# Attention stage: values of eight heads weighed together, twice a batch

**Profile.** The page is one execution under the profiler, slowest core; times in us unless marked ns, Lnnn a source line. Parts: engine busy times, 40 slices in busy tenths (PEclk is TensorE's granted clock), DMA queues, the critical chain, the costliest instruction groups (busy, mean ns, idle before and its releaser), DMA issues. The chain is left out here.

```text
span 1193.3 us, 28140 instructions
## 1 busy us (share of the span) xinstructions
PE 1101.8 (92%) x9260; PEld 937.0 (79%) x9261; DVE 892.2 (75%) x2048; ACT 700.7 (59%) x1585; POOL 428.2 (36%) x557
## 2 busy tenths in 40 slices
PE   5868888799999799999999978999899999999998
PEld 1335666689898677777776658999899999999998
DVE  5858999666676688888988738868676676676676
ACT  1377887465564276666675655546655555555553
POOL 1237887631310211110112002777222232231775
PEclk8978999999999799999999898989999999999999
DMA  9246552100002445454462205788544544554675
GB/s 322 85 157 233 191 187 72 55 1 0 0 0 53 104 98 132 85 118 99 93 121 62 55 3 196 275 294 295 178 160 164 170 162 164 167 166 152 201 246 164
DMA packets 97574, 163.51 MB, mean 137 GB/s; under 512 B 12048, under 2 KB 72228, under 8 KB 95172
## 3 DMA queue, kind: packets, MB, share of 16 engines
q1 hardware_dynamic: 87652, 135.05, 38.5%
q0 software_dynamic: 9104, 26.49, 6.5%
q10 hardware_dynamic: 720, 0.71, 0.2%
HBM read 102.47 MB, written 33.69 MB: 114 GB/s over the span
## 5 line engine op out<-in xcount | busy, mean ns | idle before, releaser
L1793 DVE TENSOR_REDUCE c_mx<-d_bank 128x2 f32<-128x512 f32 x256 | 164.3, 685 | 18.8 <-PE d_bank L1945 18.5
L1708 ACT ACTIVATE c_probs<-c_t 128x512 f32<-128x512 f32 x248 | 134.7, 598 | 26.7 <-PE c_t L1971 25.9
L2926 ACT ACTIVATE d_g_full<-d_bank,d_e_bias 128x256 f32<-128x256 f32 x156 | 77.8, 499 | 107.7 <-PE d_bank L34 107.7
L32 PE MATMUL d_bank<-de_zt_hi,d_e_hi 128*128 128x256 f32 x312 | 90.9, 291 | 0.0
L33 PE MATMUL d_bank<-de_zt_lo,d_e_hi 128*128 128x256 f32 x312 | 87.9, 282 | 0.0
L34 PE MATMUL d_bank<-d_w_hi,d_g_lo 128*128 x312 | 87.8, 281 | 0.0
L33 PE MATMUL d_bank<-d_w_lo,d_g_hi 128*128 x312 | 87.8, 281 | 0.0
L32 PE MATMUL d_bank<-d_w_hi,d_g_hi 128*128 x312 | 87.8, 281 | 0.0
L34 PE MATMUL d_bank<-de_zt_hi,d_e_lo 128*128 128x256 f32 x312 | 87.3, 280 | 0.0
L1641 POOL CAST c_ct_hi<-c_c_raw 128x512 fp32r<-128x512 f32 x15 | 9.2, 612 | 210.7 <-PE c_misc L34 210.7
L3086 POOL DMA_INDIRECT d_w_lo<-d_y_rows,d_pos x64 | 65.9, 1029 | 36.9 <-DMA d_y_rows<-de_ys 17.7
(11 more groups left out here) (432 smaller groups left out, 3849.5 us busy)
## 6 DMA issues: line engine op xcount, KB each, us to landing
d_e_raw<-in_w SPq DMA_DIRECT2D x39, 514.0 KB, 3.7
a_mb<-a_maxima SPq DMA_DIRECT2D x16, 1024.0 KB, 7.2
d_w_hi<-d_zt_kept SPq DMA_DIRECT2D x26, 512.0 KB, 4.9
d_y_rows<-de_ys SPq DMA_DIRECT2D x39, 256.0 KB, 2.1
d_z_in<-d_z_rows POOLq DMA_DIRECT2D x37, 256.0 KB, 4.1
c_kt<-c_k_hi SPq DMA_DIRECT2D x64, 128.0 KB, 3.1
c_qt<-c_q_hi SPq DMA_DIRECT2D x64, 128.0 KB, 3.8
d_zt_kept<-d_w_hi SPq DMA_DIRECT2D x20, 256.0 KB, 3.4
```

The source lines that it names most:

```text
L32: tensor.matmul(out, lhs_hi, rhs_hi, start=start, stop=False)
L1708: act.activation(probs[h % PR][:], t_bank(n, p, k), ACT.Exp).then_inc(exp_done, 1)
L1793: dve.tensor_reduce(mx[n % 2][:, :, k, p:p + 1], s_ps[h % SB], AX.X, ALU.max).then_inc(max_done, 1)
L2926: act.activation(g_full[:, m, :], hid[m][:, 0:TOK], ACT.Gelu, bias=bias[u][:, m:m + 1]).then_inc(gelu_full, 1)
```

**Timings so far.**

| what | value |
|---|---|
| time, median of 3 | 1196.12 us (1195.76 to 1199.69) |
| the profiled execution's own time | 1194.9 us |
| its span | 1193.3 us |
| PE busy | 1101.8 us, 92% |
| DVE busy | 892.2 us, 75% |
| ACT busy | 700.7 us, 59% |
| POOL busy | 428.2 us, 36% |
| 510 to 550 us: PE, DVE, ACT busy | 39.91, 35.32, 27.23 us of 40 |
| 510 to 550 us: granted clock of PE | 1.00 |

**Reference program.**

```python
def _L1_xattn_ref(query, key_value, Wq, Wkv, Wc):
    HIDDEN = 256
    NUM_HEADS = 16
    HEAD_DIM = HIDDEN // NUM_HEADS
    ...
    q = query @ Wq
    kv = key_value @ Wkv
    k, v = (kv[..., :H], kv[..., H:])
    ...
    scale = hd ** (-0.5)
    scores = jnp.einsum('bhsd,bhtd->bhst', q * scale, k)
    probs = jax.nn.softmax(scores, axis=-1)
    y = jnp.einsum('bhst,bhtd->bhsd', probs, v)
    y = y.transpose(0, 2, 1, 3).reshape(B, S, H)
    return y @ Wc
```

**Patch.** The values are weighed for eight heads at once, after slot 4 (heads 0 to 7) and after slot 1 of the next batch (heads 8 to 15); their copy from PSUM is one instruction of twice the size. Twelve instead of eight buffers hold exponentials. In the last batch heads 8 to 11 keep slot 6. The projection of values is made in two halves, in slots 2 and 3, instead of whole in slot 3. The matrix of maxima that is transposed is padded with zeros from 32 columns to 128. The rest of the order stays.

```diff
+    EARLY, LATE = tuple(range(QUADS // 2)), tuple(range(QUADS // 2, QUADS))
-    PR = 8
+    PR = 12
+    MW = P // (2 * PAIRS * 2)
...
-        m_tok = sb("m_tok", [P, J, 2, 2, PAIRS], F32R)
+        m_tok = sb("m_tok", [P, J, MW, 2, 2, PAIRS], F32R)
...
+            pool.memset(m_tok[:, :, 1:].bitcast(F32), 0.0).then_inc(built, 1)
...
-            def keep_outputs(n, g):
-                act.wait_ge(pv_done, n * H + QUAD * (g + 1))
-                after(act, o_turned, 2 * (n - 1) + g // 2 + 1)
-                act.activation(ot[:, g, :], o_ps[:, g % 2, :], ACT.Copy).then_inc(ot_done, 1)
+            def keep_outputs(n, groups):
+                first, last = groups[0], groups[-1] + 1
+                act.wait_ge(pv_done, n * H + QUAD * last)
+                after(act, o_turned, 2 * (n - 1) + first // 2 + 1)
+                act.activation(ot[:, first:last, :], o_ps[:, first % 2:first % 2 + last - first, :], ACT.Copy).then_inc(ot_done, last - first)
...
                     if s == 1 and n >= 1:
-                        keep_outputs(n - 1, QUADS - 1)
+                        keep_outputs(n - 1, LATE)
...
-                    if s in (2, 4, 6):
-                        keep_outputs(n, s // 2 - 1)
+                    if s == 4:
+                        keep_outputs(n, EARLY)
+                    if s == 6 and n == B - 1:
+                        keep_outputs(n, LATE[:1])
...
-            def project_v(n):
+            def project_v(n, blocks):
                 pe.wait_ge(q_lo_done, n + 1)
-                for j in range(J):
+                for j in blocks:
...
-                mm.then_inc(v_done, 1)
+                if blocks[-1] == J - 1:
+                    mm.then_inc(v_done, 1)
...
                 for j in range(J):
-                    mm = pe.transpose(even_bank(n)[0:2 * H, 0, j * P:(j + 1) * P],
-                                      m_tok[:, j].rearrange("p k r h -> p (k r h)").bitcast(F32), ident[:])
+                    mm = pe.transpose(even_bank(n)[:, 0, j * P:(j + 1) * P],
+                                      m_tok[:, j].rearrange("p w k r h -> p (w k r h)").bitcast(F32), ident[:])
...
-            def weigh_values(n, g):
-                pe.wait_ge(exp_done, n * H + QUAD * (g + 1))
-                after(pe, ot_done, QUADS * n + g - 1)
-                if g == 0:
+            def weigh_values(n, groups):
+                pe.wait_ge(exp_done, n * H + QUAD * (groups[-1] + 1))
+                after(pe, ot_done, QUADS * n + groups[0])
+                if groups[0] == 0:
                     pe.wait_ge(va_done, n + 1)
...
-                    if s == 3 and n + 2 < B:
-                        project_v(n + 2)
+                    if s in (2, 3) and n + 2 < B:
+                        project_v(n + 2, (s - 2,))
...
-                    if s in (2, 4, 6):
-                        weigh_values(n, s // 2 - 1)
+                    if s == 4:
+                        weigh_values(n, EARLY)
+                    if s == 6 and n == B - 1:
+                        weigh_values(n, LATE[:1])
                     if s == 1 and n >= 1:
-                        weigh_values(n - 1, QUADS - 1)
+                        weigh_values(n - 1, LATE)
```

More of the change, by code:

```diff
@@ L1752, in _ @@
                         split_k(n + 3)
-            keep_outputs(B - 1, QUADS - 1)
+            keep_outputs(B - 1, LATE[1:])
             routed_hi(0)
@@ L1797, in split_max @@
                 after(dve, m_turned, n)
-                dve.tensor_tensor(m_tok[:, :, :, 0, :], mx[n % 2][:], mx[n % 2][:], ALU.max).then_inc(m_hi_done, 1)
+                dve.tensor_tensor(m_tok[:, :, 0, :, 0, :], mx[n % 2][:], mx[n % 2][:], ALU.max).then_inc(m_hi_done, 1)
                 dve.wait_ge(m_hi_done, n + 1)
-                dve.tensor_tensor(m_tok[:, :, :, 1, :], mx[n % 2][:], m_tok[:, :, :, 0, :], ALU.subtract).then_inc(m_tok_done, 1)
+                dve.tensor_tensor(m_tok[:, :, 0, :, 1, :], mx[n % 2][:], m_tok[:, :, 0, :, 0, :], ALU.subtract).then_inc(m_tok_done, 1)
             def divide(n, half):
@@ L1950, in turn_max @@
             def turn_max(n):
+                if n == 0:
+                    pe.wait_ge(built, R + 1)
                 pe.wait_ge(m_tok_done, n + 1)
@@ L1973, in shifted_scores @@
                             mm.then_inc(t_done, 1)
-            def weigh_values(n, g):
-                pe.wait_ge(exp_done, n * H + QUAD * (g + 1))
-                after(pe, ot_done, QUADS * n + g - 1)
-                if g == 0:
+            def weigh_values(n, groups):
+                pe.wait_ge(exp_done, n * H + QUAD * (groups[-1] + 1))
+                after(pe, ot_done, QUADS * n + groups[0])
+                if groups[0] == 0:
                     pe.wait_ge(va_done, n + 1)
[L1980 to L1986, removed]
+                for g in groups:
+                    for j in range(J):
+                        for i in range(QUAD):
+                            h = QUAD * g + i
+                            mm = pe.matmul(o_ps[OSLOT * i:OSLOT * (i + 1), g % 2, :], va[n % R][:, j, h, :],
+                                           probs[(n * H + h) % PR][:, j, :], start=(j == 0), stop=(j == J - 1))
+                            if j == J - 1:
+                                mm.then_inc(pv_done, 1)
             def turn_outputs(n, half):
@@ L2044, in _ @@
             scores(0, 1)
-            project_v(0)
+            project_v(0, range(J))
             scores(0, 2)
@@ L2050, in _ @@
             scores(0, 4)
-            project_v(1)
+            project_v(1, range(J))
             scores(0, 5)
@@ L2087, in _ @@
                         turn_outputs(n, 0)
-                    if s in (2, 4, 6):
-                        weigh_values(n, s // 2 - 1)
+                    if s == 4:
+                        weigh_values(n, EARLY)
+                    if s == 6 and n == B - 1:
+                        weigh_values(n, LATE[:1])
                     if s == 1 and n >= 1:
-                        weigh_values(n - 1, QUADS - 1)
+                        weigh_values(n - 1, LATE)
             routed_turn(0)
-            weigh_values(B - 1, QUADS - 1)
+            weigh_values(B - 1, LATE[1:])
             routed_turn(1)
```

**Effect.** Change in run time: +0.7%.

The changed kernel takes 1205.77 us (median of 36 runs), the kernel before 1196.47 us (median of 36 runs beside them). The ratio of the two, taken from runs made side by side, is 1.007, 95% interval 1.0059 to 1.0081: slower, by 8.4 us at that ratio. The profiled execution has a span of 1203.0 us, against 1193.3.

A forecast was written before the change was run, and what follows sets the result against it. PE, never idle, was taken as the bound, with slot 7's projection held by VectorE's division. Stretches of 5.8 and 13.1 us made 18.9 a batch; 4.5 us over 13 batches plus perhaps 0.7 led to 1201 us, range 1190 to 1213.

The forecast's parts named there:

- the waiting stretch: Slot 5 to slot 7's projection of keys, which waits for VectorE's division: shrinks by about 0.2 us to 5.8, not by 1.0.
- the rest of the batch: Projection of keys to the next slot 5: 12.50 us plus 1.00, minus 0.3, minus 0.2, plus about 0.1, giving 13.1.
- a merger: Weighing two groups of four heads together drops array shape changes between them: an estimated 0.15 us saved for each of two.
- Slots 1 and 4: Slots that ended on exponentials before the change: some 0.2 us of PE time saved there.
- the outputs' turn in slot 2: The second outputs' turn waits for the larger copy: plus about 0.1 us a batch.
- the 0.35: Growth of each steady batch, to 18.9 us; over some 13 batches 4.5 us.
- The halved projection and the padded transpose: Halving the values' projection and padding the maxima: claimed neutral.
- the last two batches: There slot 0 waits for maxima to be placed: adds perhaps 0.7 us.
- a lower clock as a way up: A new wait of about 1 us in each batch lowers the granted clock, making the kernel slower; no separate chance given.

**Why the prediction was right, and where its size was off.**

**The main cause.** Slower, because the values of heads 8 to 11 were taken out of slot 6. They cost PE 1.00 us there, and that time was free: a little later PE's projection of keys in slot 7 has to wait for VectorE to finish addition, norm, maxima and division, an unbroken sequence that ended 5.68 us after slot 5 before the change and 5.57 after. PE started the projection 6.01 us after slot 5 before, 5.72 after, so a full us of work taken out brought it forward by only 0.3 us, and by 0.2 against the kernel with the group put back; the moved group was paid again in slot 1, which grew by 0.8 us. A batch went from 18.54 to 18.90 us. With that group alone put back into slot 6, and all else of the change kept, the wait is gone, a batch takes 18.16 us and the kernel 1196.21 us against 1198.58 before: slower turns into 0.25% faster (interval 0.06 to 0.45%). Set against that kernel, the changed one saves 0.87 us in slot 6, gives 0.69 back in slot 7 (0.45 of it in front of the projection, the rest on the way, 0.17 us of it a wait of weight loads for VectorE's maxima), and pays 0.94 more in slots 1 and 2. With the early heads parted again and the late eight kept together, a batch took 19.29 us: merging the late heads costs about 0.75 us a batch, merging the early ones saves 0.38.

**The forecast of the waiting stretch** was 5.8 us from slot 5 to the projection, where PE's own work, 6.01 us less the group's 1.00, would allow 5.0. Measured 5.72. Moving the norm out of VectorE's sequence drew it to 5.22, which shows that the sequence set it.

**The forecast of the rest of the batch** was 13.1 us, from 12.50. Measured 18.90 - 5.72 = 13.18. Its terms: for a merger 0.15 us was an estimate with no row behind it; measured, it saves 0.13 us (32 instructions in 1.87 us, against twice 1.00). Slots 1 and 4, which had taken 1.73 and 1.79 us and ended on exponentials, take 2.54 each, so 1.00 us of added work each came out as about 0.8 with the merger's saving in it, where the forecast makes 0.75; the outputs' turn in slot 2 waits 0.17 us for the larger copy, where 0.1 was said. The two stretches of the forecast add up to 18.9, which is 0.4 us over its own 18.51 and not the 0.35 that it went on with; measured 0.36, so that slip did no harm. What the sum had too small is the early merger: it saved 0.38 us a batch, 0.25 in slot 4 as forecast and another 0.11 to 0.13 in slot 5, whose cause is open.

The Trainium skill, page "TensorEngine Tiling (Array Packing)", section "Key Properties", says that a change of tiling mode drains TensorE; the trace agrees as far as the 0.13 us of a merger go: such a change costs something, but little.

**The halved projection and the padded transpose** were called neutral. Put alone into the kernel before they left a batch at 18.53 us, and the kernel's ratio of 1.0018 has 1 in its interval.

**That PE cannot pass the waiting projection** is the order of its instructions: nothing of slot 0 starts before 524.67 in the trace after. The Trainium skill, page "PSUM — Partial Sum Buffer", section "Engine vs sequencer instructions", states that matmuls start and complete in program order; the trace agrees.

**The term that was mis-sized is the last two batches.** The prediction added "perhaps 0.7" us for them, and reached 1201; the measured ratio means 8.4 us, or 1205. In the traces, one of each kernel, the steady stretch of eleven batches gives 4.0 us (203.9 to 207.9), as forecast. But from slot 0 of the fourteenth batch to slot 0 of the last it is 38.67 instead of 37.01 us, and from there to the last product of values 17.84 instead of 15.98: 3.5 us together. There PE waits at slot 0 for the maxima's placement, longer than before since slot 6 is shorter (2.50 against 1.58 us idle), so emptying slot 6 saves nothing. Soon after, the granted clock in the trace after is half (stretch, its length, busy times of PE, weight loads, DVE, ACT and POOL, then the clock):

```profile
681.23:685.96 4.73, 4.73 (x42) 2.31 (x42) 1.87 (x3) 1.08 (x2) 0.00 (x0) 0.50 0.00 0
...
701.14:705.44 4.30, 4.29 (x36) 1.89 (x36) 0.00 (x0) 0.93 (x2) 0.00 (x0) 0.50 0.00 0
```

The late group of eight falls whole into each of these stretches and takes 3.57 us from start to start instead of 1.87. Before, heads 8 to 11 stood in slot 6, ahead of the wait and at the full clock (1.00 us), and only heads 12 to 15 stood behind it (1.87 us at the half clock). The trace of the kernel before has, at the first of these waits:

```profile
674.08 0.51 PE L1971 MATMUL c_t<-c_qt,c_kt 50*128 50x256 f32 x4 [1.58 <-DMA c_qt<-c_m_row]
...
676.91 1.93 PE L1983 MATMUL c_o<-c_probs,c_va 128*32 128x256 f32 x16
```

That puts 1.70 us more behind each wait, 3.4 us in all, close to the 3.5. At the full clock it would have been an estimated 1.7 us (twice 1.87 less 1.00), which is also more than 0.7.

No experiment shows this account, and the traces set a limit to it. With heads 8 to 11 put back into slot 6 of every batch, the two stretches took 39.02 and 19.18 us, longer still. The wait was as short as before, but the half clock lasted over 12 us and took in the early group of eight, which needed 3.57 us from start to start:

```profile
670.44 0.51 PE L1980 MATMUL c_t<-c_qt,c_kt 50*128 50x256 f32 x4 [1.57 <-DMA c_qt<-c_m_row]
...
680.67 3.64 PE L1993 MATMUL c_o<-c_probs,c_va 128*32 128x256 f32 x32
```

In the kernel before with nothing but the halved projection and the padding, the same wait was followed by the full clock, and a group of four took 1.01 us:

```profile
677.22 0.50 PE L1976 MATMUL c_t<-c_qt,c_kt 50*128 50x256 f32 x4 [1.59 <-DMA c_qt<-c_m_row]
...
679.56 1.07 PE L1988 MATMUL c_o<-c_probs,c_va 128*32 128x256 f32 x16
```

Over all seven traces the two stretches together take 51.6 to 53.0 us in the three kernels without a group of eight, and 55.7 to 58.2 us in the four with one. So the last two batches do cost more by several us; which part is due to the late group, and which to a half clock that differs from trace to trace, stays open.

The prediction named a lower clock as a way up, but in every batch: in the steady batches it stayed at 1.00, with a hole of about half a us in each. The 9.7 us by which the profiled span grew are these 4.0 and 3.5, plus 0.9 ahead of attention and 1.3 behind it, where nothing was changed, plus 1.0 in the first batch and its preparation, minus 1.0 in the thirteenth batch, which has a pause in both traces. What made these last two is not known, and the first slot 0 comes up to 6 us apart in the traces of the kernels here.

**What the prediction did not see:** the second wait, for the maxima's placement, already close behind the division in the steady batches. It changed no term, since the division came last, but it is why moving the norm ahead of slot 5's maxima, which relieves VectorE alone, brought a batch only to 18.75 us.

**What to carry to other kernels.**

When PE is busy all the time, its work in a slot may still be filling another engine's latency. Before moving work between slots, compare for each slot the time from PE's release of a sequence on another engine to PE's next need of it; shortening PE's way below that only makes a hole, and the work is paid again where it lands. A merger is worth its few tenths where both parts already stand on the far side of the wait: here the early eight heads, not the late ones. And when a wait is removed, look for the next one that ends just behind it.

**What the runs showed of the hardware.**

- In the last two batches of the changed kernel PE stood still 2.50 and 2.66 us for a DMA, ran one slot's products, stood still again for 0.74 and 0.94 us, and then worked without a break; the granted clock was 0.50, that is 1.2 instead of 2.4 GHz, over 4.7 and 4.3 us of that work (the two rows of the changed kernel above). A group of eight took 3.57 us there instead of 1.87: 1.70 us is the price of the half clock for one such group. The Trainium skill, page "TensorE: Matmul & The Clock Gate", section "HAM oscillation — how this bites in real kernels", describes gaps for transfers after which matmuls start at the low clock; the trace agrees that the low clock comes after such gaps, but the first product after the wait of 2.50 us still ran at the full one (0.34 us to the next).
- The same wait is not followed by the same clock. After 1.6 us of standing still at slot 0 of the fifteenth batch, the clock was 0.50 for over 12 us of unbroken matmuls with heads 8 to 11 put back into slot 6, 0.50 for 4 us and more in the kernel before, and 1.00 throughout in the kernel before with the halved projection and the padding.
- Matmuls of 32 output columns in four strips of the array: 32 of them in 1.87 us, 16 in 1.00, so 0.87 us for a further 16, and 0.13 us for going in and out.
- A 32-column weight and a 128-column weight in a 128-column transpose cost PE the same, 0.30 to 0.31 and 0.32 us for two.
- One instruction of ScalarE copied 128x512 out of PSUM in 0.60 us, two of 128x256 take 0.38 each: the merged copy saves ScalarE 0.17 us but ends 0.2 us later after its start than a copy of half the size, and PE's turn of the outputs in slot 2 then waited 0.17 us for it.
